# Graph layers over 100,000 nodes on one core: z opened beside the node sums, sums loaded ahead of the pads, row factors made at once, stores ahead of loads, scatter without a bounds check

## The edit

The scatter's unused rows get an index of their own in a table that is longer by 50,176 rows, and the bounds check is gone. Three of z's four banks are opened by TensorE ahead of its last node sums, the fourth behind them. The loads of the first two chunks' sums are issued ahead of `edges_done` and of the pads' stores. The factors of all rows are made in two calls (chunks 0 and 1, then the other 47) into `norm_x`. In each turn SyncE issues the stores first, then the loads for the next chunk. In the third stage ScalarE's queue takes half of the step tables and both turn tables. Left out of the diff below are declarations alone.

```diff
@@ -265,7 +264,7 @@
                           channel_multiplier=0).then_inc(chunks_known, 1)
                 pool.wait_ge(chunks_known, 1)
                 pool.memset(chunk_first[:, 0:1], N - CHUNK).then_inc(chunks_known, 1)
-                pool.iota(last_node[:, :], pattern=[[0, 1]], base=N - 1, channel_multiplier=0).then_inc(chunks_known, 1)
+                pool.iota(spare_row, pattern=[[1, ALLT]], base=NT, channel_multiplier=ALLT).then_inc(chunks_known, 1)
                 pool.iota(row_n, pattern=[[1, ET]], base=0, channel_multiplier=0).then_inc(chunks_known, 1)
                 pool.iota(ask_i[:, 0:STEP_COLS], pattern=[[P, STEP_COLS]], base=0, channel_multiplier=1)\
                     .then_inc(chunks_known, 1)
@@ -305,10 +303,12 @@
                 dve.tensor_scalar(dstg_i[:, 0:ALLT], dst_i[:, :], float(N - 1), None, ALU.min)
                 dve.drain()
                 dve.reduce_sum(blocks_f[:, :], block_in, AX_X)
-                dve.tensor_scalar(skips, is_end[:, :], -SKIP, SKIP, ALU.mult, ALU.add)
+                dve.tensor_tensor(skips, dst_i[:, :], spare_row, ALU.subtract)
                 dve.drain()
                 dve.tensor_copy(blocks_needed[:, :], blocks_f[:, :])
-                dve.tensor_tensor(row_i[:, :], dst_i[:, :], skips, ALU.add)
+                dve.tensor_tensor(skips, skips, is_end[:, :], ALU.mult)
+                dve.drain()
+                dve.tensor_tensor(row_i[:, :], skips, spare_row, ALU.add)
                 dve.drain()
 
         def chunk_at(ap, w, m):
@@ -423,14 +423,13 @@
 
                 pool.wait_ge(stored[j % 2], 16 * TILES * (j // 2 + 1))
                 pool.sem_inc(stored_blocks, 1)
-            last_row = pool.value_load(last_node[0:1, 0:1], min_val=0, max_val=N - 1)
             for j in range(BLOCKS):
                 pool.wait_ge(block_ready, j + 1)
                 for t in range(TILES):
                     a = j * TILES + t
                     pool.indirect_dma_start(
                         agg, bass.IndirectOffsetOnAxis(ap=row_i[:, a:a + 1].bitcast(U32), axis=0),
-                        rec[:, a, 0:ROW], None, bounds_check=last_row, oob_is_err=False).then_inc(stored[j % 2], 16)
+                        rec[:, a, 0:ROW], None, bounds_check=None).then_inc(stored[j % 2], 16)
                     if j and t == 2:
                         finished(j - 1)
             finished(BLOCKS - 1)
@@ -474,7 +473,7 @@
         v_made = sem("v_made")
         z = [ps[:, 0:1024], ps[:, 1024:2048]]
         ps_turn, ps_v = ps[:, 2048:3072], ps[:, 3072:4096]
-        NW_DIS, NW_SUM, NW_VAR, NW_STD, NW_SCALE, NW_SHIFT, NW_OUT = range(7)
+        NW_DIS, NW_SUM, NW_VAR, NW_STD, NW_OUT = range(5)
         root_after = [m for m in range(CHUNKS) if m % 2 or m == CHUNKS - 1]
 
         def nw_of(what, m):
@@ -522,11 +521,19 @@
                         sp.wait_ge(x1_stored[m % X_RING], 16 * (m // X_RING))
                     sp.dma_start(xd_of(m), chunk_at(x, D, m)).then_inc(xd_in[m % X_RING], 16)
 
+                def load_agg(m):
+                    if m >= 2:
+                        sp.wait_ge(agg_taken, m - 1)
+                    sp.wait_ge(o_blocks, sp.value_load(blocks_needed[0:1, m:m + 1], min_val=1, max_val=BLOCKS))
+                    sp.dma_start(ad[m % 2], chunk_at(agg, ROW, m)).then_inc(ad_in[m % 2], 16)
+
                 for j, v in enumerate((bias, gamma, beta)):
                     sp.dma_start(vecs[:, j, :], v.unsqueeze(0)).then_inc(vecs_in, 16)
                 sp.wait_ge(o_ready, BLOCKS)
                 for m in range(EARLY):
                     load_x(m)
+                for m in range(EARLY):
+                    load_agg(m)
                 sp.wait_ge(edges_done, 1)
                 sp.dma_start(src_e, src_cols).then_inc(src_e_in, 16)
                 pad = NP - N
@@ -535,12 +542,6 @@
                         .then_inc(pads_stored, 16)
                 sp.dma_start(dist[N:NP].rearrange("(p r) -> p r", p=88), zero[0:88, 0:pad // 88]).then_inc(pads_stored, 16)
                 sp.wait_ge(pads_stored, 48)
-
-                def load_agg(m):
-                    if m >= 2:
-                        sp.wait_ge(agg_taken, m - 1)
-                    sp.wait_ge(o_blocks, sp.value_load(blocks_needed[0:1, m:m + 1], min_val=1, max_val=BLOCKS))
-                    sp.dma_start(ad[m % 2], chunk_at(agg, ROW, m)).then_inc(ad_in[m % 2], 16)
 
                 def store_x1(m):
                     sp.wait_ge(x1_made, m + 1)
@@ -558,16 +559,14 @@
                         sp.wait_ge(v_stored[0], 16)
                         sp.wait_ge(dis_stored[0], 16)
 
-                load_agg(0)
                 for j in range(CHUNKS + 7):
-                    if j + 1 < CHUNKS:
-                        if j + 1 >= EARLY:
-                            load_x(j + 1)
-                        load_agg(j + 1)
                     if 0 <= j - 3 < CHUNKS:
                         store_x1(j - 3)
                     if 0 <= j - 6 < CHUNKS:
                         store_v(j - 6)
+                    if EARLY <= j + 1 < CHUNKS:
+                        load_x(j + 1)
+                        load_agg(j + 1)
                 for s in range(X_RING):
                     sp.wait_ge(x1_stored[s], 16 * len(range(s, CHUNKS, X_RING)))
                 for s in range(2):
@@ -672,14 +671,16 @@
                 act.wait_ge(o_blocks_made, BLOCKS)
                 act.activation(norm_x[:, 0, :], norm_x[:, 0, :], ACT.Sqrt, bias=eps[:, :], scale=1.0 / D).then_inc(root_x, 1)
                 def rows(m):
-                    act.wait_ge(x_scaled, m + 1)
+                    if m in (0, EARLY):
+                        act.wait_ge(x_scaled, 1 if m < EARLY else 2)
                     act.wait_ge(xd_in[m % X_RING], 16 * (m // X_RING + 1))
                     if m >= H_RING:
                         act.wait_ge(turned, m - H_RING + 1)
                     for r in range(DVE_ROWS, ROWS):
                         at = slice(r * D, (r + 1) * D)
                         last = act.activation(hd_of(m)[:, at], xd_of(m)[:, at], ACT.Relu,
-                                              bias=nw_of(NW_SHIFT, m)[:, r:r + 1], scale=nw_of(NW_SCALE, m)[:, r:r + 1])
+                                              bias=norm_x[:, 1, m * ROWS + r:m * ROWS + r + 1],
+                                              scale=norm_x[:, 0, m * ROWS + r:m * ROWS + r + 1])
                     last.then_inc(h_made, 1)
 
                 for m in range(EARLY):
@@ -786,16 +787,16 @@
                     pe.transpose(ps_e[:, 0:REC], run_v[:, 0:P], ident[0:REC, 0:REC]).then_inc(sum_carry, 1)
 
                 over_groups(pe, group, finish_block, lambda k, last: None, peeled=1)
+                for a in (0, 1, 3):
+                    pe.matmul(ps[:, a * 512:(a + 1) * 512], ones[:, :], w_ea[0:1, 0:512], start=True, stop=True)
                 node_sums(BLOCKS - 1, 0, 2 * TILES)
+                pe.wait_ge(edges_done, 1)
+                pe.matmul(ps[:, 2 * 512:3 * 512], ones[:, :], w_ea[0:1, 0:512], start=True, stop=True).then_inc(z_open, 1)
 
                 pe.wait_ge(bn_row, 1)
                 pe.matmul(ps_c[:, 0:2 * D], ones[:, :], bn_ab[:, :, :].rearrange("p j c -> p (j c)"),
                           start=True, stop=True).then_inc(bn_psum, 1)
                 pe.wait_ge(vecs_copied, 1)
-                for a in range(0, 2048, 512):
-                    last = pe.matmul(ps[:, a:a + 512], ones[:, :], b_rows, start=True, stop=True)
-                last.then_inc(z_open, 1)
-
                 def turn(m):
                     pe.wait_ge(centred, m + 1)
                     if m:
@@ -1050,25 +1051,25 @@
                     dve.tensor_scalar(rec[:, blk, CNT], pen[:, 1, :], -1.0, None, ALU.add)
                     dve.drain().then_inc(o_blocks_made, 1)
 
-                def scale_shift(m):
-                    scale, at = nw_of(NW_SCALE, m), slice(m * ROWS, (m + 1) * ROWS)
-                    if m >= S_RING:
-                        dve.wait_ge(h_made, m - S_RING + 1)
-                    dve.reciprocal(scale, norm_x[:, 0, at])
-                    dve.drain()
-                    dve.scalar_tensor_tensor(out=nw_of(NW_SHIFT, m), in0=norm_x[:, 1, at], scalar=-0.5,
-                                             in1=scale, op0=ALU.mult, op1=ALU.mult)
+                def factors(a, b):
+                    at = slice(a * ROWS, b * ROWS)
+                    dve.reciprocal(norm_x[:, 0, at], norm_x[:, 0, at])
+                    dve.drain()
+                    scale, shift = (t3(norm_x[:, i, at], ROWS)[:, :, DVE_ROWS:ROWS] for i in range(2))
+                    dve.scalar_tensor_tensor(out=shift, in0=shift, scalar=-0.5, in1=scale, op0=ALU.mult, op1=ALU.mult)
                     dve.drain().then_inc(x_scaled, 1)
+
+                def dve_rows(m):
                     dve.wait_ge(xd_in[m % X_RING], 16 * (m // X_RING + 1))
                     if m >= H_RING:
                         dve.wait_ge(turned, m - H_RING + 1)
```

(58 more changed lines are left out.)

## The computation

```python
# x 100000 x 64, 50000 edges (src, dst), dst sorted, edge_attr 50000 x 16
def layer0(h, src, dst, ea):                    # GATv2, 4 heads of 16
    xl, xr, e = h @ W_l + b_l, h @ W_r + b_r, ea @ W_e
    g = leaky_relu(xl[src] + xr[dst] + e, 0.2)
    logits = einsum(g, att)                     # per head
    alpha = softmax of logits over the edges of one dst
    out = segment_sum(xl[src] * alpha, dst, N) + bias
    out = batch_norm(out, gamma, beta)          # mean and variance over all nodes
    return gelu(out + h)
def layer1(h, src, dst):                        # GCN with self loops
    dis = 1 / sqrt(1 + number of edges into a node)
    return dis * (segment_sum((dis * (h @ W2))[src], dst, N) + dis * (h @ W2)) + b2
x = x + layer0(relu(layer_norm(x)), ...)
x = x + layer1(relu(layer_norm(x)), ...)
```

## Where the time went without the edit

| what | before |
|---|---|
| time, median of 3 runs | 2169.78 us (2168.72 to 2174.79) |
| the profiled execution's own time, and its span | 2175.59 us, 2173.8 us |
| granted clock of TensorE, mean of the span | 0.686 |
| busy share PE, DVE, ACT, POOL | 63%, 71%, 49%, 72% |
| 1300 to 1400 us: busy us of PE, DVE, ACT, POOL | 83.0, 91.5, 83.2, 77.5 |
| 1300 to 1400 us: granted clock, busy share of the DMA engines | 0.86, 0.77 |
| VectorE's one wait for the node sums, just ahead of `edges_done` | 5.5 us |
| first product with the sums (L1120), third stage's first gather | 1107.8 us, 1605.7 us |
| chain that ended last, third stage | GpSimd's gathers to 1800 us, then mostly TensorE's products (L1362) |

### Its profile

One profiled execution on the slowest core, in us unless ns is written; L12 is line 12 of the kernel. 1 busy time (PEld: TensorE's weight loads), 2 busy tenths in 40 slices (PEclk: granted clock), 3 DMA queues, 4 the chain that ended last, 5 costly groups with the idle time before them and its releaser, 6 DMA issues. The chain is left out here.

```text
span 2173.8 us, 32985 instructions
## 1 busy us (share of the span) xinstructions
PE 1370.2 (63%) x7045; PEld 1081.4 (50%) x7047; DVE 1550.4 (71%) x4551; ACT 1066.2 (49%) x2756; POOL 1568.7 (72%) x1593
## 2 busy tenths in 40 slices
PE   1331624526163442616288888888659999999998
PEld 0220523315152331405144555455449999999998
DVE  5447667586776858676759999999666766776776
ACT  1341635435163543626258888888614544443331
POOL 5777777777777777777777777777737777777740
PEclk9775866758586775858578888888775555555555
DMA  6531423224132322312157787777558888887740
GB/s 95 93 98 26 121 66 101 83 58 127 26 113 73 108 78 67 90 36 59 34 159 230 235 250 238 231 238 234 179 133 188 195 188 189 192 189 176 155 109 20
DMA packets 445804, 287.00 MB, mean 132 GB/s; under 512 B 363297, under 2 KB 394383, under 8 KB 445681
## 3 DMA queue, kind: packets, MB, share of 16 engines
q1 hardware_dynamic: 388455, 237.18, 39.5%
q0 software_dynamic: 50496, 48.42, 9.8%
q10 hardware_dynamic: 6730, 0.21, 0.8%
HBM read 172.85 MB, written 116.72 MB: 133 GB/s over the span
## 5 line engine op out<-in xcount | busy, mean ns | idle before, releaser
L590 POOL DMA_INDIRECT work<-in_x,idx_stage x784 | 770.0, 982 | 249.8 <-issue 235.2
L1362 PE MATMUL ps<-rec,work 128*128 x2368 | 520.8, 422 | 31.4 <-issue 19.9
L1362 PEld LDWEIGHTS ps<-rec,work 128*128 128x128 f32 x2368 | 510.3, 332 | 42.1 <-issue 41.2
L431 POOL DMA_INDIRECT agg<-rec,row_i x392 | 416.0, 1061 | 122.2 <-issue 118.5
L1289 POOL DMA_INDIRECT rec<-vt,edge_tab x392 | 370.6, 946 | 120.9 <-issue 115.7
L743 PE MATMUL ps<-ident,work 128*128 128x128 f32 x392 | 81.3, 370 | 424.5 <-ACT work L631 424.2
L631 ACT ACTIVATE work<-work,small 128x64 f32<-128x64 f32 x784 | 265.8, 426 | 115.8 <-DVE small L859 115.8
L743 PEld LDWEIGHTS ps<-ident,work 128*128 128x128 f32 x392 | 62.4, 190 | 436.1 <-ACT work L631 436.1
L1312 ACT ACTIVATE ps<-ps,rec 128x64 f32<-128x64 f32 x784 | 168.9, 303 | 124.0 <-PE ps L1362 122.2
L1393 DVE TENSOR_TENSOR work<-ps,norm_x 128x1024 f32<-128x1024 f32 x152 | 185.6, 1221 | 37.2 <-PE ps L1362 28.6
L1404 DVE TENSOR_TENSOR work<-ps,work x152 | 105.1, 691 | 124.0 <-ACT ps L1312 107.4
(11 more groups left out here) (221 smaller groups left out, 2147.3 us busy)
## 6 DMA issues: line engine op xcount, KB each, us to landing
work<-in_x SPq DMA_DIRECT2D x98, 512.0 KB, 4.0
agg<-work SPq DMA_DIRECT2D x49, 520.0 KB
work<-agg SPq DMA_DIRECT2D x49, 520.0 KB, 4.3
x1t<-work SPq DMA_DIRECT2D x49, 512.0 KB, 5.2
vt<-work SPq DMA_DIRECT2D x49, 512.0 KB
work<-vt SPq DMA_DIRECT2D x98, 256.0 KB
work<-x1t SPq DMA_DIRECT2D x98, 256.0 KB
out_x<-work SPq DMA_DIRECT2D x97, 256.0 KB, 2.9
```

The source lines that it names most:

```text
L431: pool.indirect_dma_start(agg, bass.IndirectOffsetOnAxis(ap=row_i[:, a:a + 1].bitcast(U32), axis=0), rec[:, a, 0:ROW], None, bounds_check= ...
L590: pool.indirect_dma_start(xg[s][:, a:a + D], None, x, bass.IndirectOffsetOnAxis(ap=idx_stage[s][:, i:i + 1].bitcast(U32), axis=0), bounds_ ...
L1362: last = pe.matmul(acc[:, bass.ds(to[k], D)], onehot[:, r * OH + k * P:r * OH + (k + 1) * P], msgs[:, bass.ds(of[k], D)], start=False, sto ...
```

## A guess before measuring

The prediction saw a race of VectorE and GpSimd's scatter in the dense stage, the scatter ending last. Third stage 24 us earlier, less 2 us for writes, plus 0 to 3 us for tables: 2170 - 23 = 2147 us, range 2138 to 2162 us.

## On the chip

New time over old: 1.0064, so slower.

| what | before | after |
|---|---|---|
| median, same series | 2169.88 us (2168.72 to 2174.79, 4 runs) | 2184.83 us (2183.52 to 2185.43, 4 runs) |
| ratio to the kernel before, 95% interval | | 1.0064 [1.0046, 1.0081] |
| span of the profiled execution, its own time | 2173.8 us, 2175.59 us | 2181.7 us, 2183.52 us |
| mean granted clock of TensorE | 0.686 | 0.680 |
| from one chunk's sums product to the next, mean of 36 | 9.59 us | 8.92 us |

A forecast was written before the change was run, and what follows sets the result against it.

The forecast's parts named there:

- The scatter would end last: Dense stage's end: VectorE reaches the last chunk near 1537 us, the scatter ends later, and most of VectorE's gain is waited away.
- The early sum loads and the opened z: Dense stage: loading the first sums early and opening z ahead give perhaps 7 us.
- 20 us less work on VectorE: Dense stage: a reciprocal (0.245 us) and a product (0.175 us) leave VectorE in each of 47 later chunks, 20 us.
- Each of 392 issues would become 0.037 us shorter: GpSimd's scatter in the dense stage: dropping the bounds check saves 14.5 us, so the scatter ends near 1546 us.
- About 4.5 us after the scatter: Dense stage's end: last chunk's product at 1551 us, third stage 31 us on at 1582 us, 24 us earlier.
- Perhaps ten thousand additional writes: Scatter: rows formerly skipped are now written, costing a little DMA time, for which 2 us were taken off the gain.
- Loading the third stage's tables on two queues: Third stage: table loads on two queues instead of one are worth 0 to 3 us.
- The rival that was given for a slower kernel: Dense stage: additional writes hold scatter issues back 0.1 us each, 39 us; time 2185 us; slower by over 0.3%: chance 0.05.

## Looking back

### Why the kernel became slower, and where the prediction failed

The prediction was 2147 us, 23 us less than before; measured were 2184.8 us against 2169.9 us. A turn is VectorE's work from one chunk to the next; held time is what the 392 scatter issues took beyond 392 times their median.

**The main cause.** The dense stage's end hangs on GpSimd's 392 scatter issues, and an issue that begins while VectorE runs an operation with two inputs in SBUF waits for it and ends about 0.85 us after it. With the row factors gone from the start of each turn, the centring product and the product with the sums (both with two SBUF inputs) start 2.2 us apart instead of 2.9 us, so close that an issue is caught by nearly the whole of the second in nearly every chunk: from 1110 to 1490 us 43 issues lost 0.91 us each there, where before 38 lost 0.18 us each. Held time rose from 31 to 63 us, and its share in the product with the sums alone from 8 to 43 us; the last issue starts at 1582.7 us instead of 1559.5 us. With the factors alone put back in their place the kernel took 2159.6 us, ratio to before 0.9936 [0.9912, 0.9959], and the last issue started at 1556.5 us. With the same factors made elsewhere in the turn, so that the two products stayed 2.2 us apart, it took 2182.9 us. With the product replaced by a reduction of equal length with one SBUF input, at the same moment of the turn, it took 2154.4 us (its result leaves out the batch norm's factor per feature), and held time was 31 us.

The Trainium skill, page "SBUF — State Buffer", section "Who interferes with whom", says that a DVE instruction with two SBUF inputs contends with a GpSimd instruction that reads SBUF, since its second input comes through the shared read interface. The traces agree, with 0.91 us for the caught issues and less than 0.01 us in operations with at most one SBUF input. The same section tells of a probe in which a `tensor_tensor` did not stall DMA, and infers as the reason that the making of descriptors needs the other interface of the shared pair; here the issues of an indirect DMA with indices in SBUF were stalled by one, and the measurement decides. Which access of the issue it is that waits, no trace shows.

**Point by point.**

- The scatter would end last, and most of the time won on VectorE would be waited away: right. VectorE was through with the chunk before at about 1547 us and waited 42.0 us for the last sums. The forecast had it at the last chunk near 1537 us; on the way it had stood 24.7 us for a load that SyncE issues behind sums which were not yet scattered, so without the scatter it would have been earlier than forecast. The early sum loads and the opened z gave 8.2 us at the first product with the sums (1099.6 instead of 1107.8 us), for which about 7 us had been put.
- 20 us less work on VectorE, a reciprocal and a product in each of 47 chunks: the mechanism was right, the size small. The turn fell from 9.59 to 8.92 us, 0.67 us for each of 47 chunks or 31 us, as the gaps around the two small operations go with them. It bought nothing, for VectorE wasn't the last.
- Each of 392 issues would become 0.037 us shorter without the bounds check, 14.5 us in all, so that the scatter ends near 1546 us: **the step that failed.** It ended at 1583.7 us. The forecast took the scatter's rate as the length of a free issue and left the held time where it was. Of a free issue 0.013 us went, 5 us in all (gathers without a check take 0.945 us, but a scatter without one takes 0.969 us). The held time grew by 32 us. With 3 us less between issues and a start 1.5 us earlier that makes the 23 us by which the last issue is late.
- About 4.5 us after the scatter the last product with the sums would run, and 31 us on the third stage would start: right but for 1 us. From the end of the last issue to the product it is 5.6 us (1583.7 to 1589.3 us), and 31.1 us on the third stage starts. With the stores ahead of the load the way from the last issue's start to the third stage fell from 46.2 to 37.7 us. This part of the change does what it should.
- Perhaps ten thousand additional writes would cost 2 us: the scatter's queue moved 3.92 MB more, which is 15,000 rows of 260 bytes. With the new scatter alone the kernel before became slower, 2179.1 us, ratio 1.0030 [1.0016, 1.0043], with 8 us more held time and more waits for vt stores; how much of this is due to the writes is open. In the kernel after, where the stage waits for the scatter anyway, the old scatter is no better: 2189.3 us.
- Loading the third stage's tables on two queues would be worth 0 to 3 us: in the profiled executions the third stage is 6.8 us shorter (561.3 for 568.1 us). With the tables on one queue VectorE waited 5.2 us for one of them there, and it no longer does. The traces of the other kernels fall the same way: 568.1 to 570.4 us and a wait of 5.2 to 6.0 us in the three with one queue, 560.3 to 565.5 us and no such wait in the five with two. So the term was rather too small, though no run changed this part alone. The profiled execution of before lay 5.7 us above its median, that of after 1.3 us below; why the two spans differ by 7.9 us and the two medians by 15.0 us stays open beyond that.
- The rival that was given for a slower kernel: its number, 2185 us, was met, and its mechanism was wrong. It had the additional writes holding the issues back by 0.1 us each. With the old scatter in the kernel after the held time is the same 63 us.

Taken alone, in the kernel before, making the factors at once cost 35 us (2208.1 us, ratio 1.0154 [1.0122, 1.0186]). The kernel after with the old scatter differs from that one by the earlier loads and openings, the stores ahead of loads and the tables on two queues, and took 2189.3 us: together they gave back 19 us.

### What to carry to other kernels

Where GpSimd's indirect DMAs are on the path, read the spread of their durations and not the median: look at what VectorE runs when the long ones begin. Less work for VectorE can lengthen the path if it moves two operations with two SBUF inputs together. Small operations between them gave the issues their gap here: they cost VectorE 0.7 us a turn, and the kernel was 25 us faster with them. An operation with one SBUF input in place of one with two cost VectorE nothing and was worth 30 us; taking an input from PSUM might do the same where the program allows it, but no run tried that as a remedy. Before an engine's work is made less, ask which engine is last at the stage's end: here VectorE waited 42 us for GpSimd at the last chunk alone.

### What the runs showed of the hardware

- An indirect DMA issue of GpSimd that begins in an operation of VectorE with both inputs in SBUF ends about 0.85 us after that operation: 0.97 us became 1.88 us behind a 1.23 us operation, and in the kernel before 0.98 us became 4.01 us behind a 3.42 us one. A reduction or an operation with one input from PSUM, as long, held none (less than 0.01 us, 36 to 42 issues each). The longest hold, in the timeline of the kernel before:

```profile
1074.62 3.42 DVE L1039 TENSOR_TENSOR rec<-rec,work 128x3136 f32<-128x3136 f32 x1
...
1074.88 4.01 POOL L431 DMA_INDIRECT agg<-rec,row_i  x1 [0.30 <-issue]
```

- Two loops can fall in step: in the kernel after each of the 43 issues that began within the product with the sums came close behind its start (0.18 us in the median), and each time the issue before had begun within the centring product; 25 of those were held by it, and 18 began too late in it to be held. The product with the sums therefore took 0.91 us of each, where in the kernel before it took 0.18 us of each of 38, and no issue before these had begun within the centring product.
- The bounds check, with the dropping of rows, costs 0.013 us of an issue (0.982 and 0.969 us in the median). The additional writes show in the line of the software queue in the list of DMA queues (packets, MB, share of 16 engines), of the kernel after, below; before it was 50496 packets, 48.42 MB and 9.8%, so the dropped rows had been packets too, without bytes.

```profile
q0 software_dynamic: 50496, 52.34, 12.1%
```
